# DLRM tower in fp32 on one core: look-ups and layers placed among the turned rows, and one more one-hot unit per tile on ScalarE

## Chip, core and metric

One core of one Trainium2 chip. The metric is the device time of one execution in microseconds (us). Three runs of the kernel before gave a median of 376.37.

## What is computed

The reference, cut to what matters (B = 2048 samples, F = 26 features, D = 128):

```python
e = stack([tbl_f[ids[:, f]] for f in range(26)], axis=1)        # (B, 26, 128), gathered rows
sd = einsum('bfd,bd->bf', e, dense)                              # products with the dense vector
ss = einsum('bfd,bgd->bfg', e, e); pairs = ss[:, iu, ju]         # the 325 pairs above the diagonal
h = concatenate([dense, sd, pairs, dense], axis=1)               # (B, 607)
h = maximum(h @ W_top1 + b_top1, 0)                              # 512
h = maximum(h @ W_top2 + b_top2, 0)                              # 256
y = h @ W_top3                                                   # (B, 1)
```

## The kernel before

The batch is cut into 8 tiles of 256 samples, numbered 0 to 7, and each tile into two halves of 128. A tile goes through these stages, and the stages of neighbouring tiles are interleaved by hand in the program of each engine.

**Vectors.** Ten features have tables of 1000 rows, which stay on the chip. They are looked up in five pairs with one-hot matrices: `look_up(t, pair)` is 32 matmuls (L509, L511) into one PSUM bank, in four units of 8, each unit with its one-hot columns from the buffer `onehot`, a ring of 4 units. VectorE (DVE) makes the one-hots (L963); from tile 2 on ScalarE (ACT) makes the last unit of each pair but the first (L768, L772). The other 16 features are gathered row by row by indirect DMAs that GpSimd (POOL) issues (L464), 16 for each half, into `rows0` (half 0) or `rows1` (half 1). `turn(t, u, [g])` transposes four of these blocks (L523) once group g of half u has landed. POOL may overwrite `rows` of a half only when that half's four turns of the tile before are done.

Look-ups and turns share four PSUM banks `ps_v` in an order of blocks that is fixed ahead (`number_of`). Every block is copied out of its bank into the one buffer `vectors`: look-ups and groups 0 and 2 by ACT (L756), groups 1 and 3 by DVE (L978).

**Products.** `multiply(t, k, part)` makes the pair products of each sample by small matmuls (L540), in eight parts; k = 0, 1 need half 0 of the tile, k = 2, 3 need half 1 as well. ACT (even k, L780) and DVE (odd k, L985) copy them out. They go to DRAM and come back in another layout (L298, L312), in the last tile half by half (L352, L363).

**Layers.** `layer1(t, m)`, m = 0 to 3, `layer2(t, m)`, m = 0, 1 and `layer3(t)` run in three-pass rounded arithmetic, one tile behind the products. `layer1(t - 1, 0)` first waits for `x_split`, the step of DVE at L995, and for two steps on the pair products (ACT L788, DVE L1000). The last tile's layers (`half_layer1`, `half_layer2`, `half_layer3`) run by halves in plain fp32.

In the main part of a tile TensorE's (PE's) order before is: look_up 0, layer3 of two tiles ago, turn of half 0 group 0, look_up 1, group 1, look_up 2, group 2, look_up 3, group 3, look_up 4, then layer1 of the tile before (0, 1, 2) in turn with the products of half 0, two turns of half 1, a part of the products, two more turns of half 1, layer1(3), then the products of half 1 in turn with layer2.

Of the kernel before, what the change touches and what calls it, by code (L numbers as in the profile page):

```python
# [28 lines left out]
SUBS = 2  # L29
# [53 lines left out]
def turned_block(u, g):  # L83
# [6 lines left out]
IN_LATER_TILES = ([0, turned_block(0, 0), 1, turned_block(0, 1), 2, turned_block(0, 2), 3, turned_block(0, 3), 4]  # L90
                  + [turned_block(1, g) for g in range(GB)])
# [10 lines left out]

def number_of(t, b):

    if t == 0:
        return IN_FIRST_TILE.index(b)
    before = t * BLOCKS - (len(EARLY) if t > 1 else 0)
    return before + [c for c in IN_LATER_TILES if (t, c) not in EARLY].index(b)

# [10 lines left out]

def unit_number(t, pair):
    return t * LB + pair


def by_act(t, pair, n):

    return t >= 2 and pair > 0 and n == UNITS - 1


def act_units(t, pair, n):  # L130

    return max(t - 2, 0) * (LB - 1) + (max(pair - 1 + (pair > 0 and n == UNITS - 1), 0) if t >= 2 else 0)
# [15 lines left out]
def build_dlrm_tower(nc, ids, looked_ids, dense, tables, small_tables, w1_pairs, w1_dense, b1, w2, b2, w3, eye,  # L148
# [3 lines left out]
    with ctx:  # L152
# [225 lines left out]
        def _(sp):  # L378
# [56 lines left out]
            half_back(sp, 0, range(len(ROWS)))  # L435
            half_out(sp, 1)
            half_back(sp, 1, LAST_BY_SP)
            store(tiles - 2)
# [31 lines left out]
        def _(pe):  # L470
# [14 lines left out]
            def look_up(t, pair):  # L485
# [8 lines left out]
                else:  # L494
                    number = number_of(t, pair)
                    bank_free(number)
                    sums, done = ps_v[number % V_BANKS], turned[number % V_BANKS]
                for n in range(UNITS):
# [14 lines left out]
                    if n < UNITS - 1:  # L513
                        last.then_inc(onehot_used, 1)
                last.then_inc(done, 1)
# [11 lines left out]
            def multiply(t, k, part):  # L527
                if k % (BATCHES // SUBS) == 0 and part == 0:
                    pe.wait_ge(x_put, t + 1)
                    for bank in range(V_BANKS):  # L530
                        pe.wait_ge(vectors_out[bank], uses_to(bank, half_done(t, k * SUBS // BATCHES)))
# [123 lines left out]
            for t in range(1, tiles):  # L655
                if t >= 2:
                    look_up(t, 0)
                    layer3(t - 2)
                turn(t, 0, [0])
                if t >= 2:  # L660
                    look_up(t, 1)
                turn(t, 0, [1])
                look_up(t, 2)
                turn(t, 0, [2])
                look_up(t, 3)
                turn(t, 0, [3])
                look_up(t, 4)
# [74 lines left out]
        def _(act):  # L742
# [7 lines left out]
            def block_out(t, b):  # L750
                if by_scalar(b):
                    number = number_of(t, b)
                    bank = number % V_BANKS
                    act.wait_ge(turned[bank], number // V_BANKS + 1)
                    frm, to = block_places(b, ps_v[bank])
                    nc.scalar.copy(to, frm).then_inc(vectors_out[bank], 1)  # L756

            def make_onehot(t, pair):
# [4 lines left out]
                number = number_of(t, pair - 1)  # L763
# [46 lines left out]
            def half_layer_out(u, step):  # L810
# [3 lines left out]
                if step < M1:  # L814
                    bias = b1_sb[:, step:step + 1]
                    if (u, step) == (0, 0):
                        act.wait_ge(products, tiles * BATCHES)
# [68 lines left out]
            for t in range(1, tiles):  # L886
                if t >= 2:
                    make_onehot(t, 1)
                    block_out(t, 0)
                    layer_out(t - 2, M1 + M2)  # L890
                block_out(t, turned_block(0, 0))
                if t >= 2:
                    make_onehot(t, 2)
                    block_out(t, 1)
# [7 lines left out]
                block_out(t, turned_block(0, 2))  # L902
                if t >= 2:
                    make_onehot(t, 4)
                block_out(t, 3)
                round_x(t - 1)
# [5 lines left out]
                layer_out(t - 1, 2)  # L912
                block_out(t, turned_block(1, 0))
# [278 lines left out]
```

## Time and profile before

| | |
|---|---|
| median of 3 runs | 376.37 us (376.01 to 378.49) |
| the profiled execution's own time | 377.07 us |
| its span, first to last instruction | 375.2 us |
| so outside the span | 1.87 us |
| mean granted TensorE clock | 0.964 |
| PE busy, share of the span | 90% |
| POOL busy, share of the span | 71% |
| DVE, ACT busy | 52%, 48% |

Times in rows are microseconds from the span's start. A busy share counts an instruction from its start to its modelled end, and matmuls overlap, so "PE 90%" isn't 90% of what PE can do. POOL's 71% leaves out the time between one gather and the next.

### The profile page before, as it was taken

What the parts mean: (1) busy time and instruction counts of PE and PEld (TensorE: products, weight loads), DVE (VectorE), ACT (ScalarE), POOL (GpSimd) and SP (SyncE); (2) the same over time, 40 slices, a digit from 0 to 9 for tenths busy, and PEclk for the clock granted to TensorE, in tenths of its full rate; (3) what the DMA queues carried; (4) which work ended last, traced back from release to release, by engine and by line L of the source; (5) the groups of instructions that cost most, each with busy time, mean ns of one, the idle gap of its engine ahead of it and who ended that gap; (6) DMA issues with size and microseconds to landing.
All of it is one profiled execution on the core that took longest, in us unless ns stands there. A gap on an engine that the chain in (4) does not pass through costs nothing.

```text
span 375.2 us, 14110 instructions
## 1 busy us (share of the span) xinstructions
PE 337.3 (90%) x6260; PEld 314.0 (84%) x6260; DVE 196.8 (52%) x416; ACT 181.1 (48%) x305; POOL 265.1 (71%) x260
## 2 busy tenths in 40 slices
PE   1888678799999979999999979999999979998886
PEld 1788677787899969998999869998999969997875
DVE  3799473765276444755276434655366435653110
ACT  6786201424248621784248531784358521784132
POOL 5777777887777777777777777777777777776000
PEclk9989959999999989999999989999999989999899
DMA  7667497572255324642365414643365324642210
GB/s 253 190 214 225 83 162 191 155 180 70 86 163 153 96 57 129 163 128 75 85 171 147 101 53 121 169 124 82 87 174 148 93 52 140 156 162 73 72 50 0
DMA packets 35240, 47.23 MB, mean 126 GB/s; under 512 B 9562, under 2 KB 25324, under 8 KB 35180
## 3 DMA queue, kind: packets, MB, share of 16 engines
q1 hardware_dynamic: 23953, 28.95, 26.0%
q0 software_dynamic: 8192, 16.79, 18.4%
q8 instruction: 49, 0.80, 0.9%
q10 hardware_dynamic: 3035, 0.59, 0.9%
q14 instruction: 11, 0.09, 0.1%
HBM read 39.23 MB, written 7.74 MB: 125 GB/s over the span
## 4 chain that ended last, share of the span: by engine, by line
PE 40%; POOL 33%; issue 12%; DMA 6%; ACT 5%; DVE 3%; POOLq 0%; SPq 0%; ACTq 0%; DVEq 0%
POOL rows L464 33%; PE ps_v L509 8%; PE ps_v L511 8%; PE ps_g L540 5%; DMA rows<-in_tbl,idx 4%; PE ps_h L555 4%; PE ps_v L523 3%; PE ps_h L556 3%; ACT table_hi L828 2%; DVE onehot L963 2%; DMA staging<-in_looked_ids 1%; PE ps_h L613 1%; PE ps_h L509 1%; PE ps_h L511 1%; PE ps_h L588 1%
## 5 line engine op out<-in xcount | busy, mean ns | idle before, releaser
L464 POOL DMA_INDIRECT rows<-in_tbl,idx x256 | 264.9, 1035 | 80.2 <-issue 75.9
L509 PE MATMUL ps_v<-onehot,table_hi 128*128 128x256 f32 x608 | 150.2, 288 | 3.8 <-DVE onehot L963 3.8
L511 PE MATMUL ps_v<-onehot,table_lo 128*128 128x256 f32 x608 | 146.8, 283 | 0.0
L509 PEld LDWEIGHTS ps_v<-onehot,table_hi 128*128 128x128 f32 x608 | 116.6, 192 | 5.3 <-DVE table_lo L1045 2.8
L511 PEld LDWEIGHTS ps_v<-onehot,table_lo 128*128 128x128 f32 x608 | 116.8, 192 | 0.0
L963 DVE TENSOR_SCALAR onehot<-spread,rown_sb 128x512 fp32r<-128x512 int32 x184 | 81.9, 503 | 22.3 <-PE ps_v L511 14.9
L756 ACT COPY vectors<-ps_v 128x512 f32<-128x512 f32 x70 | 43.9, 642 | 44.9 <-PE ps_v L523 29.4
L540 PE MATMUL ps_g<-vectors 128*32 128x27 f32 x4096 | 57.0, 200 | 8.1 <-issue 6.9
L540 PEld LDWEIGHTS ps_g<-vectors 128*32 128x32 f32 x4096 | 48.4, 116 | 18.8 <-issue 11.4
L523 PE MATMUL ps_v<-eye_sb,rows 128*128 128x128 f32 x256 | 38.7, 282 | 10.8 <-DMA rows<-in_tbl,idx 9.5
L963 DVE TENSOR_SCALAR onehot<-staging,rown_sb 128x512 fp32r<-128x512 int32 x80 | 35.5, 501 | 13.1 <-PE ps_v L511 8.0
L523 PEld LDWEIGHTS ps_v<-eye_sb,rows 128*128 128x128 f32 x256 | 28.5, 142 | 15.8 <-DMA rows<-in_tbl,idx 11.0
L801 ACT ACTIVATE work<-ps_h,b_sb 128x256 f32<-128x256 f32 x28 | 13.3, 476 | 50.0 <-PE ps_h L572 50.0
L1006 DVE TENSOR_TENSOR r_lo<-work,r_hi 128x256 fp32r<-128x256 f32 x28 | 11.9, 426 | 47.6 <-ACT r_hi L802 39.7
L768 ACT ACTIVATE onehot<-spread,rown_sb 128x512 fp32r<-128x512 int32 x32 | 21.4, 716 | 28.0 <-PE ps_v L511 28.0
L978 DVE COPY vectors<-ps_v 128x512 f32<-128x512 f32 x32 | 22.1, 690 | 22.8 <-PE ps_v L523 22.8
L772 ACT ACTIVATE onehot<-onehot,ones 128x1024 fp32r<-128x1024 f32 x24 | 27.7, 1154 | 0.8
L556 PE MATMUL ps_h<-pairs_hi,w_lo 128*128 128x256 f32 x84 | 22.6, 295 | 0.0
L555 PE MATMUL ps_h<-pairs_hi,w_hi 128*128 128x256 f32 x84 | 22.4, 292 | 0.0
L805 ACT ACTIVATE work<-ps_h,b_sb 128x256 f32<-128x256 f32 x14 | 6.7, 476 | 25.1 <-PE ps_h L588 25.1
L555 PE MATMUL ps_h<-r_hi,w_hi 128*128 128x256 f32 x56 | 18.4, 328 | 0.0
L768 ACT ACTIVATE onehot<-staging,rown_sb 128x512 fp32r<-128x512 int32 x16 | 10.7, 716 | 14.1 <-PE ps_v L511 14.1
(78 smaller groups left out, 365.7 us busy)
## 6 DMA issues: line engine op xcount, KB each, us to landing
grams_out<-work SPq DMA_DIRECT2D x7, 864.0 KB, 4.5
spread<-ids_copies SPq DMA_DIRECT2D x20, 256.0 KB
rows<-in_tbl,idx POOLq DMA_INDIRECT x256
staging<-in_small_tables SPq DMA_DIRECT2D x5, 512.0 KB, 5.2
staging<-ids_copies SPq DMA_DIRECT2D x10, 256.0 KB
work<-in_small_tables SPq DMA_DIRECT2D x3, 512.0 KB
rows<-in_small_tables SPq DMA_DIRECT2D x2, 512.0 KB, 4.3
half_grams_out<-work SPq DMA_DIRECT2D x2, 432.0 KB, 2.6
```

The costliest lines, as they stand in the source:

```text
L464: nc.gpsimd.indirect_dma_start(rows[u][:, v, :], None, tables[f], bass.IndirectOffsetOnAxis(ap=idx[:, t, u, f:f + 1], axis=0),).then_inc(r ...
L509: nc.tensor.matmul(to, table_hi[:, l, chunk, :], a, start=chunk == 0 and h == 0, stop=False, skip_group_check=True)
L511: last = nc.tensor.matmul(to, table_lo[:, l, chunk, :], a, start=False, stop=chunk == CHUNKS - 1, skip_group_check=True)
L523: last = nc.tensor.transpose(ps_v[number % V_BANKS][:, n * P:(n + 1) * P], rows[u][:, v, :], eye_sb[:])
L540: last = nc.tensor.matmul(ps_g[k % GRAM_BANKS][c * COLUMNS:(c + 1) * COLUMNS, q, 0:VECTORS], vectors[:, first:first + 2 * COLUMNS - 1:2], ...
L555: nc.tensor.matmul(to, w_hi, a_hi, start=first, stop=False)
L556: nc.tensor.matmul(to, w_lo, a_hi, start=False, stop=False)
L756: nc.scalar.copy(to, frm).then_inc(vectors_out[bank], 1)
L768: last = nc.scalar.activation(to[:, c], spread_place(now), ACT.Abs, bias=rown_sb[:, chunk:chunk + 1], scale=-1.0)
L772: nc.scalar.activation(to, to.bitcast(F32), ACT.Relu, bias=ones[:, 0:1], scale=-1.0).then_inc(act_onehot_made, 1)
L963: last = nc.vector.tensor_scalar(onehot[:, unit % RING, c, :, :], spread_place(unit_number(t, pair)), rown_sb[:, chunk:chunk + 1], None, A ...
L978: nc.vector.tensor_copy(to, frm).then_inc(vectors_out[bank], 1)
```

## The change

Written as PE's order for a tile t from 2 to 6. In brackets stands what was there before.

- Half 0 of tile t: turn group 0, layer3, look_up 2, group 1, look_up 3, group 2, look_up 4, group 3. (Before: group 3 came ahead of look_up 4, and look_ups 0 and 1 of the tile stood here.)
- layer1(t - 1, 0 to 2) with three parts of the products as before. Then turn of half 1 group 0, layer1(t - 1, 3), the fourth part, group 1, look_up(t + 1, 0), group 2, three units of look_up(t + 1, 1), group 3, and at once multiply(t, 2, 0). (Before: layer1(t - 1, 3) stood between group 3 and multiply(t, 2, 0).)
- The last unit of look_up(t + 1, 1) comes after the last part of the products.
- In tile 7 layer1(6, 3), layer2(6, 0) and layer2(6, 1) come ahead of the last turn, layer3(6) right behind it, and half_layer1(0, 0) and half_layer1(0, 1) stand between the parts of the products of half 1.

DVE copies group 3 of half 0 out after the one-hots of pair 4 and ahead of the splits of x and pairs. ACT also makes the last unit of pair 0 (six more units). On SP's queue the store of tile 6 moves ahead of the last half's products. Waits follow the new order of blocks: `multiply` waits for the banks of its own tile alone, and ACT's copy of pair 0 into `vectors` waits until all products of the tile before are done.

```diff
-IN_LATER_TILES = ([0, turned_block(0, 0), 1, turned_block(0, 1), 2, turned_block(0, 2), 3, turned_block(0, 3), 4]
-                  + [turned_block(1, g) for g in range(GB)])
+IN_LATER_TILES = [turned_block(0, 0), 2, turned_block(0, 1), 3, turned_block(0, 2), 4, turned_block(0, 3)]
+def sequence(tiles):
+    blocks = [(0, b) for b in IN_FIRST_TILE]
+    for t in range(1, tiles):
+        last = [(t, turned_block(1, g)) for g in range(GB)]
+        if t < tiles - 1:
+            last = last[0:2] + [(t + 1, 0), last[2], (t + 1, 1), last[3]]
+        blocks += [(t, b) for b in IN_LATER_TILES] + last
+    return blocks
+def own_uses(bank, t, number):
+    own = [n for n in range(number + 1) if n % V_BANKS == bank and SEQUENCE[n][0] <= t]
+    return uses_to(bank, own[-1])
 def by_act(t, pair, n):
-    return t >= 2 and pair > 0 and n == UNITS - 1
+    return t >= 2 and n == UNITS - 1
...
 PE, for t in range(1, tiles):
-                if t >= 2:
-                    look_up(t, 0)
-                    layer3(t - 2)
                 turn(t, 0, [0])
                 if t >= 2:
-                    look_up(t, 1)
-                turn(t, 0, [1])
-                look_up(t, 2)
-                turn(t, 0, [2])
-                look_up(t, 3)
-                turn(t, 0, [3])
-                look_up(t, 4)
+                    layer3(t - 2)
+                for g in range(1, GB):
+                    look_up(t, g + 1)
+                    turn(t, 0, [g])
...
                 multiply(t, 1, 0)
+                turn(t, 1, [0])
+                layer1(t - 1, 3)
+                multiply(t, 1, 1)
+                turn(t, 1, [1])
                 if t == tiles - 1:
                     break
-                turn(t, 1, range(0, GB // 2))
-                multiply(t, 1, 1)
-                turn(t, 1, range(GB // 2, GB))
-                layer1(t - 1, 3)
+                look_up(t + 1, 0)
+                turn(t, 1, [2])
+                look_up(t + 1, 1, range(0, UNITS - 1))
+                turn(t, 1, [3])
                 multiply(t, 2, 0)
...
                 multiply(t, 3, 1)
+                look_up(t + 1, 1, [UNITS - 1])
             t = tiles - 1
-            multiply(t, 1, 1)
-            turn(t, 1, range(GB))
+            layer2(t - 1, 0)
+            turn(t, 1, [2])
+            layer2(t - 1, 1)
+            turn(t, 1, [3])
+            layer3(t - 1)
             multiply(t, 2, 0)
-            layer1(t - 1, 3)
+            half_layer1(0, 0)
             multiply(t, 2, 1)
+            half_layer1(0, 1)
             multiply(t, 3, 0)
             multiply(t, 3, 1)
-            for m in range(M2):
-                layer2(t - 1, m)
-            half_layer1(0, 0)
-            layer3(t - 1)
-            for m in range(1, M1):
+            for m in range(2, M1):
                 half_layer1(0, m)
...
 DVE, for t in range(1, tiles):
                 make_onehots(t, 3)
+                block_out(t, turned_block(0, 1))
                 make_onehots(t, 4)
                 block_out(t, turned_block(0, 3))
                 split_x(t - 1)
                 split_pairs(t - 1)
-                for m in range(M1 - 1):
+                for m in range(M1):
                     split_r1(t - 1, m)
-                    if t + 1 < tiles:
+                    if t + 1 < tiles and not by_act(t + 1, 0, m):
                         make_onehot(t + 1, 0, m)
```

## Rows read from the trace of the kernel before

**Rows 1.** The page, part 1: busy time (share), instructions of each engine.

```profile
PE 337.3 (90%) x6260; PEld 314.0 (84%) x6260; DVE 196.8 (52%) x416; ACT 181.1 (48%) x305; POOL 265.1 (71%) x260
```

**Rows 2.** Line 464, the gathers: ns min/median/max, first and last start; POOL's waits.

```profile
L464 POOL DMA_INDIRECT rows<-in_tbl,idx x256: 940/945/2072, 2.9 to 344.4; - x128
...
  PE ps_v L523: 1.8, 6
```

**Rows 3.** Waits: total us, times, longest; then PE's timeline, tile 6.

```profile
PE ps_v L523 <- DMA rows<-in_tbl,idx: 9.5, 6, 2.7
...
304.51 0.92 PE L523 MATMUL ps_v<-eye_sb,rows 128*128 128x128 f32 x4 [2.29 <-DMA rows<-in_tbl,idx]
```

**Rows 4.** Windows of 1 us: PE, PEld, DVE, ACT, POOL busy, PE clock, DMA, GB/s.

```profile
304.00:305.00 1.00, 0.49 (x3) 0.49 (x4) 0.00 (x0) 0.00 (x0) 0.69 (x2) 0.88 0.24 61
305.00:306.00 1.00, 1.00 (x7) 1.00 (x6) 0.53 (x1) 0.00 (x0) 0.69 (x2) 0.50 0.02 4
...
308.00:309.00 1.00, 1.00 (x65) 0.87 (x65) 0.10 (x1) 0.84 (x2) 0.86 (x1) 0.91 0.34 82
```

**Rows 5.** Timeline, PE and DVE, about the last turn: start, us, engine, line, operation.

```profile
344.71 1.53 PE L523 MATMUL ps_v<-eye_sb,rows 128*128 128x128 f32 x12
347.22 0.66 PE L523 MATMUL ps_v<-eye_sb,rows 128*128 128x128 f32 x4 [0.99 <-DMA rows<-in_tbl,idx]
347.92 0.69 DVE L978 COPY vectors<-ps_v 128x512 f32<-128x512 f32 x1 [1.39 <-PE ps_v L523]
348.82 0.91 PE L540 MATMUL ps_g<-vectors 128*32 128x27 f32 x63 [0.94 <-issue]
```

**Rows 6.** Timeline, PE and DVE, about group 3 of half 0 in tile 4.

```profile
204.26 0.60 PE L523 MATMUL ps_v<-eye_sb,rows 128*128 128x128 f32 x4
204.90 0.70 DVE L978 COPY vectors<-ps_v 128x512 f32<-128x512 f32 x1 [0.44 <-PE ps_v L523]
207.90 0.43 DVE L995 TENSOR_TENSOR x_lo<-x,x_hi 128x256 fp32r<-128x256 f32 x1 [2.31 <-ACT x_hi L784]
208.48 0.36 PE L555 MATMUL ps_h<-x_hi,wd_hi 128*128 128x256 f32 x1
```

**Rows 7.** PE's timeline, tile 5: two turns, layer1, products, layer2, products.

```profile
262.01 1.10 PE L523 MATMUL ps_v<-eye_sb,rows 128*128 128x128 f32 x8
...
262.86 0.37 PE L555 MATMUL ps_h<-x_hi,wd_hi 128*128 128x256 f32 x1
...
264.47 0.88 PE L540 MATMUL ps_g<-vectors 128*32 128x27 f32 x64
265.28 0.39 PE L555 MATMUL ps_h<-r_hi,w_hi 128*128 128x256 f32 x1
...
266.90 1.09 PE L540 MATMUL ps_g<-vectors 128*32 128x27 f32 x64
```

**Rows 8.** Timeline, PE and SP's queue, in the last tile; one window of 0.25 us.

```profile
343.83 0.94 PE L540 MATMUL ps_g<-vectors 128*32 128x27 f32 x55
345.57 0.34 SPq L352 DMA_DIRECT2D half_grams_out<-work  x1
348.29 3.93 SPq L363 DMA_DIRECT2D work<-half_grams_out  x9
355.18 0.35 SPq L352 DMA_DIRECT2D half_grams_out<-work  x1
357.65 1.99 SPq L363 DMA_DIRECT2D work<-half_grams_out  x6
...
360.50:360.75 0.25, 0.25 (x4) 0.25 (x4) 0.00 (x0) 0.00 (x0) 0.00 (x0) 1.00 0.23 51
...
365.78 0.83 PE L613 MATMUL ps_h<-work,staging 128*128 128x128 f32 x6
```

**Rows 9.** The page, part 5: ACT's one-hot instructions, us busy and mean ns.

```profile
L768 ACT ACTIVATE onehot<-spread,rown_sb 128x512 fp32r<-128x512 int32 x32 | 21.4, 716 | 28.0 <-PE ps_v L511 28.0
L772 ACT ACTIVATE onehot<-onehot,ones 128x1024 fp32r<-128x1024 f32 x24 | 27.7, 1154 | 0.8
```

More of the change, by code:

```diff
@@ L100 @@
 EARLY = [(1, 0), (1, 1)]
+def sequence(tiles):
[6 more added lines that the diff above has]
+    return blocks
+SEQUENCE = sequence(8)
 def number_of(t, b):
[L105 to L108, printed above, removed]
+    return SEQUENCE.index((t, b))
 def uses_to(bank, number):
@@ L125, in by_act @@
 def by_act(t, pair, n):
-    return t >= 2 and pair > 0 and n == UNITS - 1
+    return t >= 2 and n == UNITS - 1
 def act_units(t, pair, n):
-    return max(t - 2, 0) * (LB - 1) + (max(pair - 1 + (pair > 0 and n == UNITS - 1), 0) if t >= 2 else 0)
+    return (t - 2) * LB + pair + (n == UNITS - 1) if t >= 2 else 0
 def dve_units(t, pair, n):
@@ L435, in _ @@
             half_back(sp, 0, range(len(ROWS)))
+            store(tiles - 2)
             half_out(sp, 1)
             half_back(sp, 1, LAST_BY_SP)
-            store(tiles - 2)
             for u in range(SUBS):
@@ L483, in spread_ids, with look_up @@
                 last.then_inc(ids_spread, 1)
-            def look_up(t, pair):
+            def look_up(t, pair, some=range(UNITS)):
                 if t == 0:
@@ L495, in look_up @@
                     number = number_of(t, pair)
-                    bank_free(number)
+                    if some[0] == 0:
+                        bank_free(number)
                     sums, done = ps_v[number % V_BANKS], turned[number % V_BANKS]
-                for n in range(UNITS):
+                for n in some:
                     unit = unit_number(t, pair) * UNITS + n
@@ L512, in look_up @@
                                                     stop=chunk == CHUNKS - 1, skip_group_check=True)
-                    if n < UNITS - 1:
-                        last.then_inc(onehot_used, 1)
-                last.then_inc(done, 1)
+                    last.then_inc(onehot_used if n < UNITS - 1 else done, 1)
             def turn(t, u, some):
@@ L530, in multiply @@
                     for bank in range(V_BANKS):
-                        pe.wait_ge(vectors_out[bank], uses_to(bank, half_done(t, k * SUBS // BATCHES)))
+                        pe.wait_ge(vectors_out[bank], own_uses(bank, t, half_done(t, k * SUBS // BATCHES)))
                     if t == 1:
@@ L754, in block_out @@
                     act.wait_ge(turned[bank], number // V_BANKS + 1)
+                    if t >= 2 and b == 0:
+                        act.wait_ge(products, t * BATCHES)
                     frm, to = block_places(b, ps_v[bank])
@@ L762, in make_onehot @@
                 act.wait_ge(spread_in[now % SPREADS], (now // SPREADS + 1 - by_pe) * 16)
-                number = number_of(t, pair - 1)
+                number = number_of(t, pair - 1) if pair else number_of(t - 1, LB - 1)
                 act.wait_ge(turned[number % V_BANKS], number // V_BANKS + 1)
@@ L816, in half_layer_out @@
                     if (u, step) == (0, 0):
-                        act.wait_ge(products, tiles * BATCHES)
+                        act.wait_ge(products, (tiles - 1) * BATCHES + BATCHES // SUBS)
                     last = nc.scalar.activation(last_r1[:, u, step, :], frm, ACT.Relu, bias=bias)
@@ L901, in _ @@
                 block_out(t, 2)
-                block_out(t, turned_block(0, 2))
                 if t >= 2:
@@ L905, in _ @@
                 block_out(t, 3)
+                block_out(t, turned_block(0, 2))
                 round_x(t - 1)
@@ L912, in _ @@
                 layer_out(t - 1, 2)
+                if t + 1 < tiles:
+                    make_onehot(t + 1, 0)
                 block_out(t, turned_block(1, 0))
-                block_out(t, turned_block(1, 2))
                 layer_out(t - 1, 3)
@@ L917, in _ @@
                     break
+                make_onehot(t + 1, 1)
+                block_out(t, turned_block(1, 2))
                 layer_out(t - 1, M1)
@@ L921, in _ @@
             t = tiles - 1
-            gram_out(t, 2)
-            layer_out(t - 1, M1)
-            layer_out(t - 1, M1 + 1)
-            half_back(act, 1, LAST_BY_ACT)
-            half_layer_out(0, 0)
-            layer_out(t - 1, M1 + M2)
+            layer_out(t - 1, M1)
+            block_out(t, turned_block(1, 2))
+            layer_out(t - 1, M1 + 1)
+            layer_out(t - 1, M1 + M2)
+            half_layer_out(0, 0)
+            gram_out(t, 2)
             for step in range(1, M1):
                 half_layer_out(0, step)
+            half_back(act, 1, LAST_BY_ACT)
             for m in range(M2):
@@ L1114, in _ @@
             t = tiles - 1
+            gram_out(t, 1)
+            block_out(t, turned_block(1, 1))
             dve.wait_ge(last_weights_in, 32)
```

24 lines of the change are left out of this document (8 added, 16 removed).

## The prediction

> **What bounds the kernel now.** I read the page's first part, then the gathers' line, then PE's timeline tile by tile, then the tail. PE has 90% and looks like the bound [rows 1]. The gathers' line says otherwise: 256 gathers run from 2.9 to 344.4, one every 1.33 us, and only 1.8 us in six pieces are put down to waiting for a transpose [rows 2], so POOL never really waits for PE. PE does wait for POOL: 9.5 us in six waits for gathered rows [rows 3]. In tile 6 it waited 2.29 us for group 3 of half 1, and then the granted clock stood at 0.5 (1.2 GHz) until 308.1 [rows 3, 4]. So POOL sets the pace, PE follows with some slack, and the end is the last gather plus a tail: rows landed at 347.2 [rows 5], 28.0 us before the span's end. The change can win only in the tail. It can lose if PE's slack is used up. The sum is made in the profiled execution: span 375.2, own time 377.07, which is 0.7 above the median; the difference I get is applied to the median.
>
> **PE's slack up to the last turn.** In the kernel before, the third turn of half 1 of tile 7 ended at 346.2 [rows 5]. What is in that time without being work: five waits for rows, 9.5 - 0.99 = 8.5 us [rows 3, 5]. A recorded gap is smaller than the time lost, since records overlap: from the start of the last turn to the next matmul are 1.60 us with a recorded gap of 0.94, and a turn takes 0.43 when others follow (two from 262.01 to 262.86) [rows 5, 7]. That is 1.17 lost, 0.23 more than recorded; for five waits 1.2 more, 9.7 in all. The slow clock after three of them costs 0.12 + 3 x 0.50 + 0.09 = 1.7 us in tile 6 [rows 4], 5.1 for three of the same length. Small unexplained gaps give 0.8. Together 15.6: with no waits PE would be there at 330.6.
>
> **What the change puts ahead of the last turn.** layer1(6, 3) at 264.47 - 262.86 = 1.61, two layer2 at 266.90 - 265.28 = 1.62 each, the turn itself 0.43 [rows 7]: 5.3. So the last turn would be through at 335.9, long before its rows land at 347.2. Look-ups only change places.
>
> **Two new stalls in each tile.** (a) The last turn of half 1 is now followed at once by the products that need its rows in `vectors`. Before, layer1(t - 1, 3) lay between. Only the end of tile 7 had this order, and shows the price: turn at 347.22, DVE's copy 347.92 to 348.61, products at 348.82 [rows 5], 1.17 lost. It comes in each of tiles 1 to 6: 7.0. It can't be nothing, since the copy alone is 0.69; with a busy DVE it is more.
>
> (b) The last turn of half 0 now follows look_up 4 and is followed by layer1(t - 1, 0), which waits for the split of x. On DVE's queue that split stands behind the copy of this very turn. Before, look_up 4 (3.9 us) hid the copy: turn at 204.26, copy 204.90 to 205.60, split at 207.90, layer1 at 208.48 [rows 6]. Now: turn at 0, copy from 0.64 to 1.34, split (0.43) to about 1.69, 0.2 us to PE as at 348.61 to 348.82, layer1 at 1.89. Less the turn's own 0.43 and the 0.14 that this place loses already, 1.32. In tiles 1 to 7: 9.2. Behind the copy on DVE stand the pair split and the r1 splits, but PE's nine matmuls until it needs the former cover it. ACT's copy of half a tile's pairs isn't later than PE needs it: the round trip starts as soon as DVE's last products are out, as before.
>
> (c) The first turn of a tile takes the bank of look_up 0, which ACT may copy out only when all products of the tile before are done; one look-up unit (0.94) covers 0.65 of copy and some 0.3 of hand-over. I take 0.15, bounds 0 and 0.6; 0.9 for six tiles.
>
> **Costed at nothing.** Six more one-hot units on ACT at 2 x 0.72 + 1.15 = 2.6 us each [rows 9]: behind them on ACT wait a copy of half 1 group 0 and layer1(3)'s output, and PE needs neither for over 3 us, as a look-up of 3.75 follows. The 12 one-hot instructions fewer on DVE lie beside PE. SP's earlier store finds layer3(6) done. POOL: PE's lag below is about 10 us against the 20 us that a half's gathers take, so no gather waits, and the last rows land at 347.2 again.
>
> **The last turn.** 335.9 + 7.0 + 9.2 + 0.9 = 353.0, against 347.65 by the rows. It is late by 5.4 us: PE becomes the bound from tile 1 on, and its waits for rows in tiles 2 to 7 go away, their place being taken by waits for DVE.
>
> **The tail.** The products of half 0 end ahead of two turns, two layer2 and the last turn, 0.49 + 1.62 + 0.49 + 1.62 + 0.43 = 4.65 before 353.0: 348.35 (before: 344.77). DVE first splits layer1(6, 3)'s output, then copies: 1.3 us until the half goes to DRAM, 349.65 (before 0.8, at 345.57) [rows 8]. Then 2.72 until the reads are issued, 3.93 of issuing, and some 1.1 to land: 357.4. PE meanwhile starts the products of half 1 at 353.0 + 1.17 = 354.2, ends the first part at 355.0 and stands in half_layer1(0, 0) until 357.4, which holds up the three other parts. 0.67 for the rest of that layer, 0.85, 0.89 and 1.3 more: 361.1, and with the slow clock that every wait of over 2 us brought, 362.8 (before: 354.45). Half 1 goes out 0.7 later, 363.5, and is back 5.9 later (before: out at 355.18, the last packets about 361.0 [rows 8]): 369.4. PE has half 0 done at 367 and waits. Before, from the first such matmul of half 1 to the span's end were 375.2 - 365.78 = 9.42 [rows 8]: 378.8, and with 1.5 for the clock after this wait 380.3. Difference +5.1, so 376.37 + 5.1 = 381.5.
>
> Here the Trainium skill can be weighed ("DMA: Bandwidth & Descriptors", Anatomy of one DMA): a fixed 2.0 us plus bytes over 436 GB/s. For the half's 442,368 bytes that is an estimate of 3.0 us, where the row has 2.72 from issue to the next reads. By it each of the two trips would be 0.3 later and the time 382.1; I take the row.
>
> **Rivals.**
> 1. *POOL stays the bound, and the tail gets shorter* (the other side). If the stalls ahead of the last turn add up to under 17.1 - 5.4 = 11.7 us, 1.8 a tile instead of 2.6, the last turn waits for its rows at 347.2. The half 0 products are then out early enough. The products of half 1 end at 354.5 as before, since two half layers take the place of one slow layer1; half 1 is back at 361.1, and PE, with half 0 done, is ready: 361.1 + 9.42 + 1.5 = 372.0, or 373.2 on the median (371.7 if the clock holds). For it: POOL's margin. Against it: both stalls are read from rows. Chance of this whole gain 0.12.
> 2. *The stalls are smaller by a third or the tail absorbs them*, last turn near 349: half 0 comes back at 354, half 1 goes out near 360, the end is 1 above to 2 below the time before, 374.5 to 379. Chance 0.24.
> 3. *The clock falls in the middle too.* After a gap of 2.29 it fell [rows 3, 4]. The new gaps are 1.2 to 1.5, in 13 places, and no row has such a gap after full work. Each fall costs 1.7; with three or four, 387. Chance 0.16.
> 4. *Forecast*, 379 to 384.5: 0.48.
>
> The change does what it says: block order and waits follow one list, so no rival of that kind gets a chance.
>
> **Numbers.** A difference under 1% can't be told from none. Slower by over 1% (above 380.1) holds 0.40 of the forecast's 0.48 and all of rival 3: 0.56. Within 1%: 0.36, rival 2, the forecast's lower edge and the part of rival 1 in which the clock falls. Faster (under 372.6): 0.08. The range runs from the middle of rival 1 to rival 3: 373.5 to 387.5; the forecast's own is 379 to 384.5.
>
> **What would show it.** Right: PE's waits for gathered rows nearly gone from tile 2 on; a gap of about 0.94 between the last turn of half 1 and L540 in tiles 1 to 6; a gap of 1.2 to 1.3 ahead of L555 in each tile, ended by DVE L995; last turn near 353 and last gather still near 344.4; a wait of over 2 us at L613 in the first half layer. Wrong: the last turn near 347 with a wait for rows, or POOL waiting for L523, which would mean a lag of over 20 us.

## The result and the profile after

The changed kernel takes 385.73 us, median of four runs (384.48 to 386.98), the kernel before 376.19 with a fourth run beside its three (373.05 to 378.49). The ratio is 1.026, with a 95% interval of 1.017 to 1.035: slower, though these runs alone don't tell whether by 2%. A second set, e11 below, does: 1.032 (1.028 to 1.036), 386.09 us where the kernel before has 375.41 beside it, 10.7 us more. The forecast was 381.5, in a range of 373.5 to 387.5. The range held it; the forecast's own case (379 to 384.5) did not, for 385.73 lies 1.2 above it. Between the two profiled executions, on which the sum was made, the difference is +7.4 (384.48 against 377.07) where +5.1 was forecast. That pair sets the shortest run of the changed kernel against one of the longer ones of the kernel before.

The page of the changed kernel, part 1 (busy time, share, instructions; against [rows 1]), and part 4, the chain of work that ended last, of the changed kernel and then of the kernel before:

```profile
PE 337.6 (88%) x6260; PEld 314.0 (82%) x6260; DVE 184.2 (48%) x404; ACT 193.1 (50%) x323; POOL 267.1 (70%) x260
...
PE 80%; DVE 5%; DMA 5%; ACT 5%; issue 3%; SPq 1%; ACTq 0%; DVEq 0%
```
```profile
PE 40%; POOL 33%; issue 12%; DMA 6%; ACT 5%; DVE 3%; POOLq 0%; SPq 0%; ACTq 0%; DVEq 0%
```

PE does the same work in the same time and the span is 382.7 instead of 375.2. The chain, which had 33% of POOL in it before, is now PE's at 80% and has none: PE has become the bound.

The changed kernel's waits: what waited for what, us in total, times, longest (against [rows 3]).

```profile
DVE vectors L1001 <- PE ps_v L538: 53.2, 20, 4.4
PE ps_h L570 <- DVE x_lo L1018: 8.5, 7, 1.2
PE ps_g L555 <- issue: 8.3, 8, 2.7
PE ps_g L555 <- DVE vectors L1001: 4.9, 5, 1.2
PE ps_h L628 <- DMA work<-half_grams_out: 3.1, 2, 2.6
POOL rows L480 <- PE ps_v L538: 2.1, 7, 0.3
```

No turn waits for gathered rows any more, where 9.5 us did. In their place stand the two stalls of the forecast: seven waits of 1.2 us for the split of x (L1018), and the products' waits for DVE's copy (L1001); two of the latter, of 0.94 us each, stand under "issue".

The first stall, PE's and DVE's timelines in tile 4 of the changed kernel: start, us, engine, line, operation (against [rows 6]).

```profile
208.70 0.60 PE L538 MATMUL ps_v<-eye_sb,rows 128*128 128x128 f32 x4
210.50 0.36 PE L570 MATMUL ps_h<-x_hi,wd_hi 128*128 128x256 f32 x1 [1.21 <-DVE x_lo L1018]
```
```profile
209.33 0.69 DVE L1001 COPY vectors<-ps_v 128x512 f32<-128x512 f32 x1 [4.38 <-PE ps_v L538]
209.94 0.42 DVE L1018 TENSOR_TENSOR x_lo<-x,x_hi 128x256 fp32r<-128x256 f32 x1
210.27 0.95 DVE L1023 TENSOR_TENSOR pairs_lo<-work,pairs_hi 128x768 fp32r<-128x768 f32 x1
```

DVE had stood idle for 4.38 us because its queue is in order and the copy of the turn stood first. The split could not have run in all of that time, for it reads ACT's rounded x:

```profile
208.24 0.41 ACT L803 CAST x_hi<-x 128x256 fp32r<-128x256 f32 x1
```

It was ready at 208.65, about when the turn began, and ran 1.3 us later, at 209.94. The turn begins at 208.70 and layer1 at 210.50: 1.80, less the turn's 0.43 and the 0.14 that the place lost already, 1.23. The second stall, in the same tile (against the end of [rows 5]):

```profile
228.57 0.69 DVE L1001 COPY vectors<-ps_v 128x512 f32<-128x512 f32 x1 [3.02 <-PE ps_v L538]
229.18 2.46 DVE L986 TENSOR_SCALAR onehot<-spread,rown_sb 128x512 fp32r<-128x512 int32 x6
229.36 0.76 PE L555 MATMUL ps_g<-vectors 128*32 128x27 f32 x64 [0.83 <-DVE vectors L1001]
```

The gaps of this kind in tiles 1 to 6 are 0.94, 1.19, 0.98, 0.83, 0.94 and 1.09, mean 1.0.

The last tile, PE's and the DMA queues' timelines of the changed kernel (against [rows 5, 8]):

```profile
349.10 0.34 SPq L368 DMA_DIRECT2D half_grams_out<-work  x1
...
351.82 0.38 PE L538 MATMUL ps_v<-eye_sb,rows 128*128 128x128 f32 x2
```
```profile
351.58 4.62 SPq L379 DMA_DIRECT2D work<-half_grams_out  x9
...
353.82 0.78 PE L555 MATMUL ps_g<-vectors 128*32 128x27 f32 x64
...
357.66 1.65 PE L628 MATMUL ps_h<-work,staging 128*128 128x128 f32 x6 [2.64 <-DMA work<-half_grams_out]
...
362.25 1.45 PE L555 MATMUL ps_g<-vectors 128*32 128x27 f32 x128
...
364.43 0.35 SPq L368 DMA_DIRECT2D half_grams_out<-work  x1
...
367.32 1.39 ACTq L379 DMA_DIRECT2D work<-half_grams_out  x3
369.44 0.80 PE L624 MATMUL ps_h<-x,rows 128*128 128x128 f32 x2 [1.92 <-ACT vectors L841]
370.74 1.01 PE L628 MATMUL ps_h<-work,staging 128*128 128x128 f32 x3 [0.50 <-DMA work<-half_grams_out]
```

And its windows there: us, PE, PEld, DVE, ACT, POOL busy, PE's granted clock, DMA share, GB/s (against the window in [rows 8], where the clock was whole).

```profile
356.00:362.00 6.00, 4.34 (x78) 4.06 (x78) 0.00 (x0) 0.89 (x2) 0.00 (x0) 0.50 0.04 11
...
363.00:364.00 1.00, 1.00 (x82) 0.96 (x72) 0.25 (x1) 0.00 (x0) 0.00 (x0) 1.00 0.00 0
...
370.00:376.00 6.00, 5.16 (x23) 4.19 (x22) 0.00 (x0) 0.99 (x3) 0.00 (x0) 0.50 0.03 6
```

In the wait of 2.64 us the granted clock fell to half (1.2 GHz) and stayed there over the six microseconds of the first window, by windows of half a microsecond from 355.8 to 362.6. It fell again at 369.5, as the wait of 1.92 us ended, and stayed until 376.3. Both stretches are 6.8 us long.

From the issue of a half's sums to the issue of their reads it is 351.58 - 349.10 = 2.48 us for half 0 and 367.32 - 364.43 = 2.89 for half 1, about the 2.72 of [rows 8] that the forecast took. By the fixed 2.0 us plus bytes over 436 GB/s of the Trainium skill ("DMA: Bandwidth & Descriptors", Anatomy of one DMA), stated there for a DMA that GpSimd issues, it would be an estimate of 3.0. These DMAs are SyncE's, and neither half reached it: the measured row is nearer for half 0 and for the two together, the page's estimate a little nearer for half 1.

### The profile page after: what moved, and what is told of

It reads as the page before. It is cut to its first block, busy times and chain, and to the rows that moved or that the text cites. A ratio compares the mean times of both kernels' runs of the same rounds, so it can differ in the third digit from the quotient of the medians.

```text
span 382.7 us, 14128 instructions
## 1 busy us (share of the span) xinstructions
PE 337.6 (88%) x6260; PEld 314.0 (82%) x6260; DVE 184.2 (48%) x404; ACT 193.1 (50%) x323; POOL 267.1 (70%) x260
## 4 chain that ended last, share of the span: by engine, by line
PE 80%; DVE 5%; DMA 5%; ACT 5%; issue 3%; SPq 1%; ACTq 0%; DVEq 0%
PE ps_v L526 18%; PE ps_v L528 18%; PE ps_g L555 12%; PE ps_v L538 7%; PE ps_h L570 7%; PE ps_h L571 5%; PE ps_h L587 3%; DVE vectors L1001 2%; PE ps_h L628 2%; ACT table_hi L848 2%; PE ps_h L603 1%; DMA staging<-in_looked_ids 1%; PE ps_h L526 1%; DMA half_grams_out<-work 1%; DVE onehot L986 1%
## 5 line engine op out<-in xcount | busy, mean ns | idle before, releaser
L526 PE MATMUL ps_v<-onehot,table_hi 128*128 128x256 f32 x608 | 152.8, 291 | 2.3 <-DVE onehot L986 2.2
L528 PE MATMUL ps_v<-onehot,table_lo 128*128 128x256 f32 x608 | 148.8, 285 | 0.1
L986 DVE TENSOR_SCALAR onehot<-spread,rown_sb 128x512 fp32r<-128x512 int32 x176 | 75.1, 489 | 21.0 <-PE ps_v L528 9.8
L1001 DVE COPY vectors<-ps_v 128x512 f32<-128x512 f32 x32 | 22.0, 689 | 53.2 <-PE ps_v L538 53.2
L787 ACT ACTIVATE onehot<-spread,rown_sb 128x512 fp32r<-128x512 int32 x40 | 26.7, 717 | 24.1 <-PE ps_v L528 24.1
L986 DVE TENSOR_SCALAR onehot<-staging,rown_sb 128x512 fp32r<-128x512 int32 x76 | 32.4, 489 | 11.5 <-DMA staging<-in_looked_ids 5.1
L791 ACT ACTIVATE onehot<-onehot,ones 128x1024 fp32r<-128x1024 f32 x30 | 34.6, 1154 | 1.0
L571 PE MATMUL ps_h<-pairs_hi,w_lo 128*128 128x256 f32 x84 | 21.3, 282 | 0.0
L787 ACT ACTIVATE onehot<-staging,rown_sb 128x512 fp32r<-128x512 int32 x20 | 13.4, 717 | 12.3 <-PE ps_v L528 12.3
L570 PE MATMUL ps_h<-x_hi,wd_hi 128*128 128x256 f32 x28 | 10.5, 373 | 8.5 <-DVE x_lo L1018 8.5
```

The source lines that it names most:

```text
L526: nc.tensor.matmul(to, table_hi[:, l, chunk, :], a, start=chunk == 0 and h == 0, stop=False, skip_group_check=True)
L528: last = nc.tensor.matmul(to, table_lo[:, l, chunk, :], a, start=False, stop=chunk == CHUNKS - 1, skip_group_check=True)
L570: nc.tensor.matmul(to, w_hi, a_hi, start=first, stop=False)
L571: nc.tensor.matmul(to, w_lo, a_hi, start=False, stop=False)
L787: last = nc.scalar.activation(to[:, c], spread_place(now), ACT.Abs, bias=rown_sb[:, chunk:chunk + 1], scale=-1.0)
L791: nc.scalar.activation(to, to.bitcast(F32), ACT.Relu, bias=ones[:, 0:1], scale=-1.0).then_inc(act_onehot_made, 1)
```

## The experiments

A ratio is to the kernel before on the same chip, in brackets its 95% interval. The kernel before had a median of 374.84 us beside e1, e2, e3 and e6, of 374.72 beside e5, e8, e9 and e10, and of 375.41 beside e4, e11 and e12.

**e1: only the first stall undone.** On DVE the splits come ahead of the copy.

```diff
                 make_onehots(t, 4)
-                block_out(t, turned_block(0, 3))
                 split_x(t - 1)
                 split_pairs(t - 1)
+                block_out(t, turned_block(0, 3))
```

> Edit: on DVE the splits of x and of the pairs stand ahead of the copy of half 0's group 3; all else as in the changed kernel. Theory A (PE is the bound in the middle, and waits of PE for DVE made it so): the 1.21 us gap ahead of L570 in each of tiles 1 to 7 shrinks to some 0.2, and 0.3 to 0.5 comes back ahead of the first products, which wait for the copy instead; net 0.7 to 1.0 in seven tiles, 5 to 7 us of PE's lag, of which only the 2 to 4.5 us count by which the last turn (351.8) stood behind its rows. Expected 381 to 384, against 385.7. Theory B (the loss is made in the tail alone, by the half layer that stands among the products and waits): no change, 385 to 386.5.

Measured: 381.06, 1.019 (1.013 to 1.026). DVE and PE in tile 4 of e1:

```profile
206.63 0.42 DVE L1018 TENSOR_TENSOR x_lo<-x,x_hi 128x256 fp32r<-128x256 f32 x1 [3.79 <-ACT x_hi L803]
206.65 0.60 PE L538 MATMUL ps_v<-eye_sb,rows 128*128 128x128 f32 x4
207.20 0.36 PE L570 MATMUL ps_h<-x_hi,wd_hi 128*128 128x256 f32 x1
```

The time is at the edge of what theory A said. The seven waits are gone; layer1 follows the turn by 0.55 instead of 1.80. The step from one tile's first layer to the next fell from 42.0 to between 41.1 and 41.5 us in tiles 1 to 4 (41.5 to 42.8 behind them, 41.8 to 42.7 in the changed kernel), and the last turn came at 348.12 instead of 351.82.

**e2: only the second stall undone.** In tiles 1 to 6 the layer goes back between the last turn and the products.

```diff
                 turn(t, 1, [0])
-                layer1(t - 1, 3)
+                if t == tiles - 1:
+                    layer1(t - 1, 3)
                 multiply(t, 1, 1)
...
                 turn(t, 1, [3])
+                layer1(t - 1, 3)
                 multiply(t, 2, 0)
```

> Edit: in tiles 1 to 6 layer1(t - 1, 3) stands between the last turn of half 1 and the products that need its rows, as in the kernel before; ACT's and DVE's steps for it are moved with it. Tile 7 is as in the changed kernel. Theory A: the gap of 0.83 to 1.19 us ahead of L555 goes, 1.17 us of lost time in six tiles, 7.0 us of lag; counted until the rows bound it, 2 to 4.5 us: 381 to 384. Theory B: no change, 385 to 386.5.

Measured: 381.08, 1.017 (1.010 to 1.023), last turn at 348.21. PE and DVE in tile 4 of e2:

```profile
225.45 0.60 PE L538 MATMUL ps_v<-eye_sb,rows 128*128 128x128 f32 x4
225.80 0.37 PE L570 MATMUL ps_h<-x_hi,wd_hi 128*128 128x256 f32 x1
226.09 0.69 DVE L1004 COPY vectors<-ps_v 128x512 f32<-128x512 f32 x1 [3.73 <-PE ps_v L538]
227.41 0.95 PE L555 MATMUL ps_g<-vectors 128*32 128x27 f32 x64
```

The copy now runs under the layer. The two stalls are of about the same size, and undoing either alone still leaves a loss of 1.7 to 1.9%.

**e5: both undone**, the edits of e1 and e2 together, the new tail kept.

> Edit: both single edits of the two waits together (splits ahead of the copy on DVE; layer1(t - 1, 3) between the last turn and the products in tiles 1 to 6), tail as in the changed kernel. Theory A2 (after four runs: the lag of PE and the new tail each make a part of the loss): PE catches the rows up in the middle, so the last turn stands 1 to 4 us earlier against the last gather than with one edit, but layer1(6, 3) and the two layer2 still lie ahead of it; 377.5 to 380 where the kernel before has 375, ratio 1.007 to 1.014. Theory B2 (one edit already removes all lag that counts): as with one edit, 381, ratio 1.017 to 1.019.

Measured over ten runs: 377.11, 1.007 (1.003 to 1.011), at the lower edge of theory A2. The tile's step is 39.9 to 41.0 us from tile 1 to tile 6 and 43.7 in the last, which has a wait for rows, and the waits for rows are back (2.7 us in two, of which 0.65 ahead of the last turn, 344.10). So PE's time on the way is won, and POOL is the bound again.

**e9 and e10: the tail of before behind the new middle**, in e9 as changed and in e10 with both stalls undone. The edit puts back what stood in the last tile, on all engines:

```diff
             t = tiles - 1
-            layer2(t - 1, 0)
-            turn(t, 1, [2])
-            layer2(t - 1, 1)
-            turn(t, 1, [3])
-            layer3(t - 1)
+            multiply(t, 1, 1)
+            turn(t, 1, range(GB))
             multiply(t, 2, 0)
-            half_layer1(0, 0)
+            layer1(t - 1, 3)
             multiply(t, 2, 1)
...
```

> Edit: the changed kernel with the tail of the kernel before (in tile 7 layer1(6, 3) among the products of half 1, both layer2 behind them, no half layer among the products, the store last, ACT's and DVE's steps with them). Theory A2: PE's lag is the whole of what is left. With all layers behind the last turn, PE's account puts that turn 4.9 us earlier, at about 347 to 348 against rows at 347, so nearly nothing is left: 375 to 378, ratio 1.00 to 1.01. Rival (the lag is large by itself, since the clock or the gathers suffer): 380 and more, ratio above 1.014.

> Edit: both waits mended as in the run with both edits, and the tail of the kernel before. Theory A2: the last turn waits for its rows as before and the tail is the old one, so the time is that of the kernel before within 1%, 373 to 376, perhaps 0 to 2 us faster if PE has filled its waits and its clock doesn't fall in the middle. If the gathers alone set the pace no gain is possible here. A time above 378 would speak for a cost of the new middle that none of my terms has.

Measured: e9 380.57, 1.018 (1.011 to 1.026), which is not what theory A2 said but what its rival did ("380 and more"). e10 over ten runs 375.07, 1.001 (0.998 to 1.004), the same as before. The difference of the two, 5.5 us, is what the two stalls cost under the old tail. The gathers of the two kernels (line, operation, count: ns min/median/max, first and last start), e9 first:

```profile
L480 POOL DMA_INDIRECT rows<-in_tbl,idx x256: 940/946/1744, 2.9 to 347.8; - x128
```
```profile
L480 POOL DMA_INDIRECT rows<-in_tbl,idx x256: 940/945/1692, 2.9 to 341.9; - x128
```

The last gather began 5.9 us later where the stalls were kept. Theory A2 has nothing of the kind, and e11 below takes it up: in e9 the last turn waited 2.12 us for its rows at 350.98, so there POOL was late too.

**e6: the new tail behind the middle of before.**

> Edit: the kernel before with the tail of the changed one alone (in tile 7 layer1(6, 3) and layer2(6, 0), (6, 1) ahead of the last turn, layer3 behind it, two half layers among the products, the store first); the middle is as before. Theory A with the account of PE's work: 4.9 us of layers come ahead of the last turn, and PE had only 1 us of slack there, so the turn is at 351, 3.4 us behind its rows, half 0 is out at 347.5 and back at 355.3, the first half layer waits for it, and the time is 378.5 to 380.5. Rival C (the early layers fit ahead of the rows, and the tail gets shorter): 371.5 to 373.5. No effect: 376.

Measured: 380.42, 1.014 (1.007 to 1.021). PE in the last tile of e6:

```profile
349.30 0.60 PE L523 MATMUL ps_v<-eye_sb,rows 128*128 128x128 f32 x4
...
355.56 1.65 PE L613 MATMUL ps_h<-work,staging 128*128 128x128 f32 x6 [3.06 <-DMA work<-half_grams_out]
...
367.39 0.49 PE L609 MATMUL ps_h<-x,rows 128*128 128x128 f32 x2 [1.74 <-ACT vectors L825]
```

With the middle of before the new tail costs 5.6 us. `half_layer1(0, 0)` stands between the products of half 1 and waits 3.06 us for the sums of half 0, so three product parts are held up behind a round trip that nothing needed yet; the clock then stood at half until 361. The new tail was longer than the old one behind all three middles: by 5.6 us here, by 2.0 behind the mended middle (e5 377.11, e10 375.07), and 1.026 or 1.032 against 1.018 behind the changed one.

**e3 and e8: the half layers behind all products**, in e3 in the changed kernel, in e8 in e6.

```diff
             multiply(t, 2, 0)
-            half_layer1(0, 0)
             multiply(t, 2, 1)
-            half_layer1(0, 1)
             multiply(t, 3, 0)
             multiply(t, 3, 1)
-            for m in range(2, M1):
+            for m in range(M1):
                 half_layer1(0, m)
```

> Edit: in the tail half_layer1(0, 0) and (0, 1) stand behind all products of half 1 instead of among them; ACT's first half layer output moves behind its copy of the products. Both theories expect a gain here, of different size. Working: products of half 1 start at 353.8 in the changed kernel and would end at 357 instead of 363.7; half 1 is back near 364 instead of 370.7; PE has half 0's layers done by then. Theory B (all of the loss is here): 376 to 377.5, back at the kernel before. Theory A (part is the lag of the last turn, 351.8 against 347.2): 6 to 7 us less than 385.7, 378.5 to 380.

> Edit: the kernel before with the new tail, and the two half layers moved behind all products of half 1. Theory D (from the run that did this to the changed kernel: four parts of products in a row use up PE's instructions faster than they are loaded, gaps of 2.40 and 2.02 us without any wait, ended by nothing that the profile shows): again one or two gaps of about 2 us marked issue between L540 and L540, and a time within 1% of the new tail alone, 379 to 382. Theory E (those gaps were a chance of that run, or came from the read-back beside them): no such gaps and 6 us less than the new tail alone, 373 to 375.

Measured: e3 384.67, 1.028 (1.022 to 1.034), no gain on the changed kernel, so both theories for it, which had 376 to 380, failed. e8 over ten runs 377.5, 1.008 (1.004 to 1.012), 0.6% less than e6 by the ratios: theory D's gaps came, and the time lies between the two theories. The wait for half 0 is gone in both, but another came in its place. PE in e3's last tile, and four of its windows:

```profile
356.97 1.26 PE L555 MATMUL ps_g<-vectors 128*32 128x27 f32 x121
360.62 1.43 PE L555 MATMUL ps_g<-vectors 128*32 128x27 f32 x128 [2.40 <-issue]
364.07 0.32 PE L555 MATMUL ps_g<-vectors 128*32 128x27 f32 x7 [2.02 <-issue]
```
```profile
358.00:359.00 1.00, 0.22 (x25) 0.11 (x11) 0.00 (x0) 0.00 (x0) 0.00 (x0) 1.00 0.39 88
359.00:360.00 1.00, 0.00 (x0) 0.00 (x0) 0.00 (x0) 0.00 (x0) 0.00 (x0) 1.00 0.07 12
...
361.00:362.00 1.00, 1.00 (x108) 0.92 (x95) 0.00 (x0) 0.47 (x1) 0.00 (x0) 0.85 0.06 16
362.00:363.00 1.00, 0.05 (x4) 0.00 (x0) 0.00 (x0) 0.00 (x0) 0.00 (x0) 0.50 0.00 0
```

So the gaps took 4.4 us, and behind the first of them the clock fell at 361.3 and stood at half until 368.5, through the half layers too. "Issue" says that PE waited for nothing that the profile shows. The DMA view of e3 has one packet of the instruction queue just ahead of each gap, at 358.0 and 361.6 (in e8 at 350.8 and 354.4, ahead of gaps from 351.06 and 355.38), and one more at 365.2, behind which PE did not stop; it shows for 358 to 359:

```profile
q8 instruction: 1, 0.02, 7.3%
```

The reading that fits is that product matmuls are so short (128 of them in 1.43 us) that the loading of PE's program falls behind when four parts follow on each other. The coincidence is shown in e3 and e8 (gaps of 2.40 and 2.08 there), the cause is not. The kernel before had such a gap already, in its first tile, whose 256 products follow on each other:

```profile
62.33 2.81 PE L540 MATMUL ps_g<-vectors 128*32 128x27 f32 x203 [0.83 <-DVE vectors L978]
67.47 0.69 PE L540 MATMUL ps_g<-vectors 128*32 128x27 f32 x53 [2.33 <-issue]
```

The changed kernel, with a layer between the parts, has no such gap in its last tile and has the other wait.

**e11, e4: the changed kernel again, and the title's other part undone**, the last quarter of the one-hots of pair 0 back on DVE.

```diff
 def by_act(t, pair, n):
-    return t >= 2 and n == UNITS - 1
+    return t >= 2 and pair > 0 and n == UNITS - 1
```

> The changed kernel itself, with no edit, beside e4 and e12 on one chip: what two profiles of one program differ by, and whether its late gathers are its own. In the changed kernel's first trace the last gather began at 347.17 us, in the kernel before at 344.44, and in the kernels with one or both of the stalls mended at 341.1 to 342.5. Gathers that have under 0.1 us of VectorE's work beside them take 0.94 us in every trace, those with 0.8 us or more 1.15 in the changed kernel and 1.10 to 1.11 in the mended ones. Theory A, the lateness is the program's own (its order lays more of VectorE's work beside gathers): the last gather begins again between 346 and 349, and the time is 1.020 to 1.030 of before. Theory B, it is chance of one run or one chip: the last gather begins at 341 to 345, while the last turn stays near 351 to 352, since PE's stalls set it.

> The changed kernel with the title's second part undone: the last quarter of the one-hot columns of the first pair is made by DVE again, twelve more 128x512 compares of 0.49 us on DVE (5.9 us in all) and twelve fewer activations of 0.72 and six of 1.15 us on ACT (15.5 us), the order of look-ups and layers left as changed. Theory A, neither engine is near PE's path there and the part is worth nothing either way: 0.995 to 1.005 of the changed kernel run beside it, the last turn within 1 us of that one's. Theory B, DVE's work lengthens the gathers beside it (0.94 us with none, 1.15 with 0.8 us or more): the last gather begins 0.5 to 1.5 us later than in the changed kernel, and the time is 1 to 2 us longer only if the last turn then waits for rows. Theory C, ACT was the late one of the two in the middle: the time is 1 to 3 us shorter.

Measured: e11 386.09, 1.032 (1.028 to 1.036); e4 386.80, 1.034 (1.029 to 1.039). The title's second part makes no difference that can be told, as it was costed. The last gather began at 346.82 in e11 and 347.56 in e4. With 347.17, e3's 347.97 and e9's 347.75 all five traces with both stalls lie between 346.8 and 348.0 and the eight others between 341.1 and 344.4, so the late gathers belong to the program and not to one run. The 0.74 between e4 and e11 is what theory B said of e4, but the middle of before alone ranges from 342.31 (e6) to 344.44, so one trace of each doesn't show it. The upper edge of 1.030 that was expected for e11 is missed by 0.002.

Most of what the gathers are late by can be read from their durations. In tile 4 of the changed kernel, POOL at the time of DVE's pair split at 210.27 and of its one-hots at 229.18, both shown above:

```profile
209.12 0.94 POOL L480 DMA_INDIRECT rows<-in_tbl,idx  x1 [0.30 <-issue]
210.37 1.67 POOL L480 DMA_INDIRECT rows<-in_tbl,idx  x1 [0.30 <-issue]
```
```profile
230.08 1.28 POOL L480 DMA_INDIRECT rows<-in_tbl,idx  x1 [0.30 <-issue]
```

Over all thirteen traces, in tiles 1 to 7, the 664 gathers with no DVE work beside them took 0.94 us in the mean; 578 that had over 0.5 us of one-hot compares beside them 1.13; 36 with over 0.5 us of the pair split 1.33; 53 with over 0.5 us of a copy from PSUM 0.94. The Trainium skill has a rule for it ("SBUF — State Buffer", SBUF: two separate sides): DVE and GpSimd share a pair of SBUF ports, some DVE operations hold it for the whole instruction (those in a two-port mode, and those with two SBUF inputs against a GpSimd operation that reads SBUF), and a DMA that GpSimd issues then waits to write its descriptors. The durations beside the pair split, which has two SBUF inputs, agree with that. The 128x256 splits have two as well, and beside them gathers took 0.94 in the mean all the same, so the durations agree in part. Counting from 0.94 a gather, the lengthening adds up to 26.0 us in the changed kernel (e9 25.5, e11 24.5, e4 26.9) and to 21.2 in e10 (e5 21.0, e1 21.5, e2 20.9): 4.8 us of the 5.3 by which the changed kernel's last gather begins later than e10's, 4.3 of e9's 5.9, 3.3 of e11's 5.0, and 2.4 of e3's 6.1. The rest is longer pauses between gathers: 0.6 us more than in e10 in the changed kernel, 1.6 in e9 and in e11, 3.7 in e3, where one gather waited 3.52 us for PE's look-ups at 114.35. e1 differs from the changed kernel in the order of DVE's work alone, and its last gather began at 342.34; that DVE's work lengthens a gather beside it is read from what coincides in the traces. Which of DVE's pieces falls on which gather differs with the order; why undoing either stall alone brings nearly the whole of it back was not taken apart.

**e12: an order from what the runs had priced**: e5's middle, no half layer among the products, pieces of layers between them.

```diff
-            turn(t, 1, [2])
-            layer2(t - 1, 1)
-            turn(t, 1, [3])
-            layer3(t - 1)
+            turn(t, 1, [2, 3])
+            layer2(t - 1, 1, range(0, M1 // 2))
             multiply(t, 2, 0)
-            half_layer1(0, 0)
             multiply(t, 2, 1)
-            half_layer1(0, 1)
+            layer2(t - 1, 1, range(M1 // 2, M1))
             multiply(t, 3, 0)
+            layer3(t - 1)
             multiply(t, 3, 1)
-            for m in range(2, M1):
+            for m in range(M1):
                 half_layer1(0, m)
```

> The middle with both stalls mended (as in e5 and e10), and a last tile of its own: the fourth first layer and the first second layer of tile 6 ahead of the last turn, where PE waited 4.57 us for rows in e10; half of the other second layer between the last turn and the products; a piece of layer between products, so that no more than two product parts follow on each other; no half layer before the products are done. Theory A, what each earlier run priced adds up: the last turn ends at 344 to 345.5, four product parts of 2.05 us, 3 us of layers and at most one stretch at half clock between put their end at 354 to 357, half 1's sums come back 6.5 us behind (360.5 to 363.5), and the span ends 8 to 9.5 us later, at 370 to 373: 0.990 to 0.998 of before. Theory B, the tail stays as long as in e10 whatever is moved, since the round trip of half 1 and the layers behind it follow the last products: their end at 355 to 358 and 19.3 to 20.8 us behind it, 374 to 377, that is 1.000 to 1.008 of before.

Measured over twelve runs: 374.39, 0.998 (0.995 to 1.001). PE in its last tile, and a window:

```profile
345.49 1.12 PE L538 MATMUL ps_v<-eye_sb,rows 128*128 128x128 f32 x4 [3.52 <-DMA rows<-in_tbl,idx]
```
```profile
345.00:350.00 5.00, 4.51 (x139) 4.24 (x140) 0.69 (x1) 0.19 (x1) 0.00 (x0) 0.50 0.21 42
```

The products ended at 355.45, which both theories allow, and the span at 374.1, in theory B's range; the median's ratio is at theory A's edge, and the profiled execution (375.95) was among the longest of the twelve. PE waited 3.52 us for the last rows. The clock fell in that wait, at 344.2, and stood at half until 354.5, through nearly all of the products that set the end. e12 is no faster than before by what these runs can tell, and none of the kernels is.

## Why the prediction was right in its direction, and where its size was off

**PE becomes the bound, and its waits for rows go: right.** No such wait is left, and the last turn ended at 351.82 + 0.43 = 352.25 where 353.0 was forecast.

**Stall (b), 1.32 each: right**, 1.23 by the rows of tile 4, in all of tiles 1 to 7. **Stall (a), 1.17 each: right**, a mean recorded gap of 1.0, and 1.2 with the 0.23 by which the forecast found a gap under-recorded. e1 and e2 show each by itself, e5 both: the tile's step went from 42.0 to between 41.1 and 41.8 in tiles 1 to 4 with one undone, and to 39.9 to 40.6 with both.

**Stall (c), 0.9 in all: did not come.** No turn of tiles 2 to 7 waits for ACT's copy; the one such wait in the trace, 1.36 us, is at 35.58 in tile 0. With it gone, the last turn is 0.75 us ahead of the forecast.

**"No gather waits, and the last rows land at 347.2 again": its second half failed.** No gather waited for over 0.3 us on PE, but the last one began at 347.17 instead of 344.4 [rows 2], 2.7 later (4 to 5 later than in e6 and e8, which have the middle of before). The forecast had POOL lose time only by waiting; its gathers also ran longer beside DVE's work, by 26.0 us in all against 24.0 before and 21.7 in e6, and the new order lays that work otherwise. It didn't reach the sum, since PE came later still, by 351.82 against rows at about 349.9 (2.74 behind the last gather's start, as from 344.44 to 347.2). But the margin of 5.8 us was one of 2, and in e9, whose last turn has 4.9 us less of layers ahead of it, PE did wait for rows.

**The tail: right in its parts and too short.** Half 0's sums: 357.66, forecast 357.4. From there to the end of half 1's products 6.04 us, forecast 5.4, so 363.70 for 362.8. Half 1 goes out 0.73 later, as forecast, and PE takes its first matmul on the returned sums 6.31 later, forecast 5.9: 370.74 for 369.4. From there to the span's end 11.96, forecast 10.92: 382.7 for 380.3. The terms that were mis-sized are those for the slow clock, 1.7 and 1.5. What is left of the two stretches without them is 3.7 and 9.42, and 6.04 and 11.96 were measured: 2.3 and 2.5, which hold the slow clock. They were read from tile 6, where half clock ran from 304.8 to 308.2 [rows 4]; in the tail it stood twice as long, 6.8 us, once about each wait. The round trip of half 1 was 0.4 longer than forecast. ACT issues three of its reads itself, from 367.32 on for 1.39 us, and a copy that PE waits for (1.92 us) stands behind them; but PE waited 0.50 us for the sums after that, so this is not shown to cost anything.

**The rivals.** Rival 3's time, 387, lies nearest to the result, but its mechanism did not happen: in the changed kernel no stretch at half clock lies between 73 and 355 us, though thirteen gaps of 0.8 to 1.2 us do, so these gaps did not bring the clock down. The forecast's own mechanism gave the result, with 2.4 us more at the span's end, 2.1 of them behind the return of half 0's sums. The rest, from +7.4 in the profiled pair to +9.5 in the medians and +10.7 in e11, is how the runs of either kernel scatter (373.05 to 378.49 for before), and is not explained by any row: the sum was made on one of the longer runs of before, so the forecast's +5.1 is only half of what the larger sets show. That the range still held the time owes something to its width, which reached up to rival 3.

**Where the loss comes from**: the new middle with the old tail costs 1.8% (e9), the new tail with the old middle 1.4% (e6), both together 2.6% and 3.2% (the changed kernel, e11). With both stalls undone the middle costs nothing (e10, 1.001), and wins nothing either, since POOL's gathers set the pace there.

## What to carry to other kernels

Where two steps change places, look on every engine's queue at what stands behind the moved step: a split that was ready as the turn began ran 1.3 us later, because a copy that waits for that turn stood ahead of it, and cost PE 1.2 us a tile; one line moved on that queue takes this wait away. Taking waits away from an engine that another one paces won nothing here, and a layer that needs a round trip has no place between the products that start the next round trip. Price a wait at the end of a kernel with the half clock behind it, and by more than one row: the stretches at half clock in the trace before were 3.4 us long, one 10.2, and in the tail they came to 6.8.

## What the runs showed of the hardware that was not expected

- A gather that GpSimd issues takes 0.94 us alone, 1.13 beside VectorE's one-hot compares, and 1.33 beside a pair split of 0.95 us (1.67 in the rows above); beside copies from PSUM it stays at 0.94. With VectorE's order alone changed, the last of 256 gathers began 4.5 to 4.8 us earlier (342.34 in e1, 346.82 and 347.17 with the order of the changed kernel).
- Four product parts in a row, 256 matmuls of 32 columns, bring two gaps of 2.0 to 2.4 us in which PE waits for nothing that is recorded, each behind a packet of the instruction queue.
- In e3 the clock stayed whole through a gap of 2.40 us and fell at 361.3, 0.7 us behind its end with PE at work, while in the changed kernel it fell within the wait of 2.64 us, 0.8 after its start. So a fall can come behind a gap as well as in it.
- The stretch at half clock about a wait was 3.4 us in tile 6 before, 6.8 us twice in the last tile of the changed kernel, and 10.2 us in e12.
